# Moving one pair of layer-norm statistics four steps later in VectorE's order

**Profile.** How to read it: one execution, slowest core, us unless ns; L and a number is a source line. 1 busy time by engine, 2 the same in 40 slices (tenths; PEclk the granted TensorE clock), 3 DMA queues, 4 the chain that set the end, 5 groups by cost and what they waited for, 6 DMA issues and landing times.

```text
span 262.5 us, 6355 instructions
## 1 busy us (share of the span) xinstructions
PE 251.3 (96%) x2288; PEld 210.7 (80%) x2288; DVE 227.7 (87%) x416; ACT 142.3 (54%) x237; POOL 181.8 (69%) x226
## 2 busy tenths in 40 slices
PE   6989999999989999999999999999999999999993
PEld 3867888898979897887897899888788887777683
DVE  2879888777989999998799789989999899887896
ACT  4477798635274455457352658663437475266340
POOL 3185899999997929899759697466378554563371
PEclk9999999999999999999999999999999999999999
DMA  6999940502752846466048236563535525110204
GB/s 192 314 369 387 384 118 2 120 0 62 172 130 61 181 133 164 114 145 122 2 112 201 54 109 141 124 159 86 146 100 126 124 61 123 42 42 4 81 0 160
DMA packets 29110, 33.93 MB, mean 129 GB/s; under 512 B 4056, under 2 KB 20632, under 8 KB 29080
## 3 DMA queue, kind: packets, MB, share of 16 engines
q1 hardware_dynamic: 29080, 33.54, 47.3%
HBM read 25.00 MB, written 8.39 MB: 127 GB/s over the span
## 4 chain that ended last, share of the span: by engine, by line
PE 74%; DVE 8%; POOL 7%; issue 4%; ACT 3%; DMA 2%; SPq 1%; DVEq 0%; POOLq 0%; ACTq 0%
PE psum L964 12%; PE psum L966 11%; PE psum L965 11%; PE psum L1143 9%; PE psum L1128 6%; PE psum L1106 5%; PE psum L1058 4%; PE psum L1059 4%; PE psum L1130 3%; PE psum L1104 2%; PE psum L988 2%; ACT E L776 2%; PE psum L1048 2%; DMA X<-L_attn_a_x 2%; POOL X L606 2%
## 5 line engine op out<-in xcount | busy, mean ns | idle before, releaser
L633 POOL TENSOR_SCALAR_AFFINE_SELECT E<-E 128x512 f32<-128x512 f32 x64 | 40.4, 656 | 36.4 <-ACT E L776 36.2
L776 ACT ACTIVATE E<-psum 128x1536 f32<-128x1536 f32 x32 | 46.3, 1448 | 30.6 <-PE psum L1143 16.3
L913 DVE TENSOR_REDUCE nmax<-psum 128x4 f32<-128x512 f32 (+1 forms) x64 | 59.4, 944 | 1.9 <-PE psum L1106 1.8
L964 PE MATMUL psum<-XT_lo,wb_hi 128*128 128x256 f32 x128 | 37.5, 293 | 0.9 <-DVE XT_lo L839 0.9
L965 PE MATMUL psum<-XT_hi,wb_lo 128*128 128x256 f32 x128 | 36.2, 282 | 0.0
L966 PE MATMUL psum<-XT_hi,wb_hi 128*128 128x256 f32 x128 | 36.1, 282 | 0.0
L964 PE MATMUL psum<-wb_lo,XT_hi 128*128 128x256 f32 (+1 forms) x96 | 32.6, 340 | 0.1
L640 ACT ACTIVATE parts<-SH 128x512 bf16<-128x512 f32 x32 | 19.9, 626 | 21.8 <-POOL SH L626 12.6
L966 PE MATMUL psum<-wb_hi,XT_hi 128*128 128x256 f32 (+1 forms) x96 | 30.6, 319 | 0.0
L965 PE MATMUL psum<-wb_hi,XT_lo 128*128 128x256 f32 (+1 forms) x96 | 30.6, 319 | 0.0
L1106 PE MATMUL psum<-QK 128*128 128x128 bf16 x256 | 28.9, 220 | 0.2 <-DVE nmax L913 0.2
(11 more groups left out here) (119 smaller groups left out, 667.7 us busy)
## 6 DMA issues: line engine op xcount, KB each, us to landing
qk_parts<-parts SPq DMA_DIRECT2D x16, 384.0 KB, 2.8
QK<-qk_parts SPq DMA_DIRECT2D x32, 192.0 KB
QK<-qk_parts SPq DMA_DIRECT2D x32, 128.0 KB
X<-L_attn_a_x SPq DMA_DIRECT2D x8, 256.0 KB, 5.9
QK<-qk_parts SPq DMA_DIRECT2D x32, 64.0 KB
out<-X SPq DMA_DIRECT2D x6, 256.0 KB, 2.2
wb_raw<-L_attn_b_wk SPq DMA_DIRECT2D x1, 1024.0 KB, 10.1
wb_raw<-L_attn_b_wv SPq DMA_DIRECT2D x1, 1024.0 KB, 11.8
```

Of the source, the lines that this page charges most:

```text
L633: last = nc.gpsimd.affine_select(out=e, in_=e, compare_op=ALU.is_ge, fill=0.0, base=0, pattern=[[0, GH], [1, P]], channel_multiplier=-1)
L776: nc.scalar.activation(E[:, n % 2], bank(3, 3), ACT.Exp, scale=float(HD) ** -0.5).then_inc(done[k], 1)
L913: nc.vector.tensor_reduce(nmax[:, u % 2, g::NG, t], (bank(1, 2) if t else bank(0)).rearrange("p (h k) -> p h k", h=GH), AX, ALU.max, negat ...
L964: nc.tensor.matmul(out_, stat[0], mov[1], start=first, stop=False)
```

**Timings so far.**

| what | before |
|---|---|
| median of 3 runs | 264.29 us (263.94 to 264.35) |
| the profiled execution | 264.26 us, span 262.5 us |
| TensorE busy | 251.3 us (96%) |
| VectorE busy | 227.7 us (87%) |
| GpSimd busy | 181.8 us (69%) |
| ScalarE busy | 142.3 us (54%) |
| chain that ended last | PE 74%, DVE 8%, POOL 7%, issue 4%, ACT 3% |

**Task.**

```python
x = x + attn_a(layernorm(x), Wqkv, bqkv, Wo, bo)          # norm 1: one head of 128
x = x + ffn(layernorm(x), qweight, scale, zero, bias)     # norm 2: int4 weights, 512 x 512
x = x + attn_b(layernorm(x), wq, wk, wv, wo)              # norm 3: 32 heads of 16, rotary, causal
x = x + ffn(layernorm(x), qweight, scale, zero, bias)     # norm 4
```

**Modification.**

`("LN", 2, 3, 0)` leaves its place behind `("WD", 3, 0)` and stands directly ahead of `("LN", 2, 3, 1)`, behind `("TL", 3, 1, 1)`. No other step changes its place. Of VectorE's own steps, `MX` 0,0,0, `MX` 0,0,1, `WD` 3,1, `TL` 3,1,0 and `TL` 3,1,1 now come ahead of it.

```diff
-    ("BA", 1, 3, 0), ("FS", 2, 2, 1), ("VP", 1, 1), ("VV", 1), ("RO", 3), ("VP", 0, 1), ("WD", 3, 0), ("LN", 2, 3, 0),
-    ("NO", 3, 1, 0), ("SL", 0), ("S", 0, 0, 0), ("S", 0, 0, 1), ("NO", 3, 1, 1), ("MX", 0, 0, 0), ("BA", 1, 3, 1),
-    ("MX", 0, 0, 1), ("WA", 3, 1), ("WD", 3, 1), ("VV", 0), ("T", 3, 1, 0), ("T", 3, 1, 1), ("TH", 3, 1, 0),
-    ("TL", 3, 1, 0), ("T", 2, 2, 1), ("RP", 2), ("RP", 3), ("TH", 3, 1, 1), ("T", 2, 2, 0), ("TL", 3, 1, 1),
-    ("S", 0, 1, 0), ("S", 0, 1, 1), ("P1", 2), ("LN", 2, 3, 1), ("TH", 2, 2, 1), ("MX", 0, 1, 1), ("R1", 2),
+    ("BA", 1, 3, 0), ("FS", 2, 2, 1), ("VP", 1, 1), ("VV", 1), ("RO", 3), ("VP", 0, 1), ("WD", 3, 0), ("NO", 3, 1, 0),
+    ("SL", 0), ("S", 0, 0, 0), ("S", 0, 0, 1), ("NO", 3, 1, 1), ("MX", 0, 0, 0), ("BA", 1, 3, 1), ("MX", 0, 0, 1),
+    ("WA", 3, 1), ("WD", 3, 1), ("VV", 0), ("T", 3, 1, 0), ("T", 3, 1, 1), ("TH", 3, 1, 0), ("TL", 3, 1, 0),
+    ("T", 2, 2, 1), ("RP", 2), ("RP", 3), ("TH", 3, 1, 1), ("T", 2, 2, 0), ("TL", 3, 1, 1), ("S", 0, 1, 0),
+    ("S", 0, 1, 1), ("P1", 2), ("LN", 2, 3, 0), ("LN", 2, 3, 1), ("TH", 2, 2, 1), ("MX", 0, 1, 1), ("R1", 2),
```

**Forecast.** TensorE was taken to bound the kernel, busy 251.3 of 262.5 us, but waiting behind VectorE where the change acts. 264.29 - 0.83 + 0.15 gave about 263.6 us, 8 in 10 between 263.2 and 264.4 us.

**Effect.** The kernel needs nearly the same time, 0.23% less.

Before 264.26 us (median of 22 runs, 263.77 to 265.43), after 263.72 us (22 runs, 263.27 to 264.78). The ratio is 0.9977, with a 95% interval of 0.9968 to 0.9986: faster by 0.23%, or 0.54 us (0.37 to 0.85 us by the interval). The profiled execution's span is 262.0 us, against 262.5 us.

What follows compares the result with a forecast made beforehand.

Steps and rivals of the forecast that it cites:

- What bounds the stretch: Where the change acts, TensorE stands still behind VectorE, waiting 0.88 us until 78.84 us for batch 1's second lo part.
- How far the second lo part comes forward: On VectorE, batch 1's second lo part ends about 0.83 us earlier, near 78.0 us; all that moves forward has its inputs.
- The delayed statistics cost nothing: GpSimd's scaling reads both halves, and the second half's statistics still start near 78.70 us, so the delay itself is free.
- VectorE then runs as before and only TensorE is ahead: From about 78.70 us on, VectorE's timing is unchanged; TensorE keeps its lead where the others have slack.
- What TensorE gives back: Later, at exponentials (0.4 us in two waits) or just-in-time loads of stacked queries, TensorE loses 0.15 us of lead.
- The slower way: TensorE's earlier projections write PSUM while VectorE and ScalarE read it, stretching VectorE's crowded stretch behind: 264.9 us; slower, chance 0.08.

**Why the prediction was right, but for one size.**

The main cause of the measured outcome: TensorE had waited 0.88 us, until 78.84 us, for the second lo part of batch 1 that VectorE makes, and VectorE made a pair of statistics ahead of it that nobody needed before the other half's. With the statistics behind it TensorE's projections start at 77.98 us, 0.86 us earlier. Of this, 0.47 us are lost at 93.0 us, where TensorE now waits for the loads of unit 2's stacked queries and keys (a unit is 8 heads of one batch). About the rest reaches the end: 0.45 us by the profiled executions, 0.54 us by the medians (264.26 to 263.72 us; the forecast was 263.6 us).

- **What bounds the stretch** (TensorE stands still behind VectorE's second lo part): right. With the statistics put between the two lo parts, so that the maxima, the sum and the first lo part were early and only the second was not, the kernel took 264.44 us, as long as the kernel before at 264.55 us (ratio 1.0009, 0.9995 to 1.0022).
- **How far the second lo part comes forward** (0.83 us, with every input there, projections near 78.0 us): right. The forecast for the attention sum was 76.02 us, measured 75.93 us; for the lo parts from 76.7 us, measured from 76.64 us; the projections came at 77.98 us.
- **The delayed statistics cost nothing**: right. The other half's statistics start at 78.66 us, against 78.70 us, and GpSimd's scaling needs both.
- **VectorE then runs as before and only TensorE is ahead**: right up to 84 us, and this is what limits the gain. VectorE starts the last part of unit 3's queries and keys, from which their store and then the loads of unit 2 follow, at 84.43 instead of 84.50 us.
- **What TensorE gives back** (0.15 us, at the exponentials or at loads that land just in time): the mis-sized term. It was 0.47 us, all at the loads. They had a margin of 0.17 us in the kernel before (last landing 93.23 us, scores 93.40 us), and the last landing came only 0.26 us earlier. The waits for the exponentials stayed at 0.4 us. A landing ahead of its use is no wait in the profile before, so its margin has to be read from the landing itself; the prediction named the place and did not read it. The forecast gain of 0.68 us still lies in the measured interval of 0.37 to 0.85 us, so the time alone would not have shown this miss; the traces do.
- **The slower way** (TensorE's earlier writes stretch VectorE's and ScalarE's work): not seen. Behind the start of the projections, VectorE took 5.77 us from the other half's statistics to the last part of unit 3, against 5.80 us before, and its busy time over the whole execution was 227.4 us, against 227.7 us; ScalarE's was 142.3 us in both.

That the loads took the 0.47 us was shown by having ScalarE issue two of the six, in place of SyncE. With the change, the scores of unit 2 then started without a wait, and the lead (how much earlier TensorE is than in the kernel before) was 0.88 us there. Without the change the same move left the scores where they stood, and the time too (264.62 us, ratio 1.0000, 0.9983 to 1.0017).

The whole lead still did not go further. VectorE took 0.14 us of it: at 95.02 us TensorE starts scores that had to wait for a step of VectorE, ended at 94.88 us, which reads a PSUM bank that these scores write next. At 117.0 us TensorE waited 0.28 us for two 4 KB loads of rows of maxima, which SyncE issues behind the six loads of unit 5, and 0.29 us of lead remained. With these two issued by ScalarE too, no wait for a DMA was left in the profile's list of TensorE's waits, and the lead behind 117 us was 0.73 us.

That landings cut the lead at these two places is shown by the traces, one execution of each kernel. That the end comes earlier by it is not shown by the times: against the kernel before, the ratio was 0.9977 for the change alone and 0.9971 with the loads moved, with the two of unit 2 alone as with all four, and the intervals overlap.

The Trainium skill says in "DMA: Bandwidth & Descriptors", section "Rules for kernel authors", that spreading DMAs over issuing engines gives no bandwidth, since all run on the same 16 DMA engines, and "only saves sequencer issue time". This case agrees: in the kernel before, with two of six loads issued by ScalarE, the issues ended near 88.2 instead of 89.3 us, 1.1 us earlier, and the last load landed 1.24 us earlier.

**What to carry to other kernels.**

An operation whose reader also waits for a later one belongs behind whatever another engine waits for now; read from the trace that every input of what moves forward is there, and the gain at that place is about the length of what was taken away (here 0.86 us for 0.83 us). Then follow the engine that gets ahead to the next things it reads from elsewhere: a load that landed 0.17 us ahead of its use is no wait in the profile, and yet it caps the gain. A lead that is capped in one place is not won by mending that place alone, when the next landing, or another engine, stands just behind it: here VectorE took 0.14 us of what was won, and two small loads 0.45 us.

**What the runs showed of the hardware that was not expected.**

Two small loads took longer than 4 us while large ones were under way, and another queue hardly changed that. The two 4 KB loads of the maxima's rows of unit 3 were issued by SyncE from 112.86 us in the kernel before, straight behind six loads of unit 5 (64 to 192 KB each), and the second landed at 117.51 us, 4.65 us later and 0.08 us ahead of its use at 117.59 us. Issued by ScalarE from 113.99 us, while SyncE issued the loads of unit 5 (111.50 to 115.28 us), the second landed at 118.27 us, 4.28 us later. So what the move gave was mainly the earlier issue. Of the 32 arrivals that make up the two landings, 31 stood at 116.57 us in the kernel before, and the last came 0.94 us behind them; near 195 us the last of 32 came 1.00 us behind the others. Why one arrival is so late was not tried.

One profiled execution, of the changed kernel with two loads of unit 2 and the maxima's rows of unit 3 issued by ScalarE, shows TensorE at a lower clock after it stood still, far ahead of these edits (timeline, then the busy times of 16.39 to 19.23 us, with the granted clock as the first figure behind the last bracket):

```profile
13.82 1.13 PE L1019 MATMUL psum<-wo,TR 128*128 128x512 f32 x2 [0.52 <-DMA wo<-L_attn_a_Wo]
16.39 1.11 PE L1037 MATMUL psum<-ident,E 128*128 128x128 f32 x4 [1.45 <-DVE E L834]
17.16 0.67 PE L982 MATMUL psum<-wqkv_lo,XT_hi 128*128 128x384 f32 x1
17.63 0.52 PE L983 MATMUL psum<-wqkv_hi,XT_lo 128*128 128x384 f32 x1
17.95 0.52 PE L984 MATMUL psum<-wqkv_hi,XT_hi 128*128 128x384 f32 x1
```

```profile
16.39:19.23 2.84, 2.83 (x11) 2.84 (x11) 1.99 (x5) 1.60 (x4) 2.15 (x2) 0.50 1.07 383
```

TensorE waited 0.52 us for a load of weights and then 1.45 us for VectorE, and products of 384 columns then followed each other 0.32 us apart, at a granted clock of 0.50 (1.2 GHz). In the kernel before, behind a wait of 1.27 us at the same place and with a granted clock of 1.00 from 13 to 20 us (2.4 GHz), they came 0.17 us apart. That execution was 1.10 us behind the kernel before when the second wait ended and 2.36 us behind at 19.6 us, so 1.26 us came at the lower clock.
